# Attention scores in a four-layer kernel: one f32 product replaced by three f32r products on split queries and keys

## The chip, the cores and the metric

The kernel runs on one core of a Trainium2 chip. The metric is the device time of one launch in microseconds. The profile shows one execution; its engines are TensorE (PE, with its weight loads as PEld), VectorE (DVE), ScalarE (ACT), GpSimd (POOL) and SyncE (SP), which issues most of the transfers.

## What the reference computes

Four layers with residuals over x (4 x 512 x 512): a routed expert layer with four experts chosen by token, a routed layer with eight experts of which two are taken per token, a cross-attention with eight heads, and a dense layer with a small routed low-rank part. The change is in the third:

```python
qh = q.reshape(B, h, dq, Lq)          # q: layernorm(x), 64 rows a head
kh = k.reshape(B, h, dq, Lk)          # k = v = ctx_2048
qk = jnp.einsum('bhdq,bhdl->bhql', qh, kh) * scale
sm = jax.nn.softmax(qk, axis=-1)
ret = jnp.einsum('bhql,bhdl->bhdq', sm, vh)
...
x = x + jnp.tanh(g_xattn[1]) * _L1_xattn_ref(_layernorm(x, axis=-1), ctx_2048, ctx_2048, L1_xattn_gamma)
```

A head's queries and keys are 64 rows of x and of the context, with 512 columns; the scores are 512 x 512 a head, the contraction runs over the 64 rows.

## The kernel before

The program is written by hand, engine by engine: each engine has its own instruction list, and semaphores set the order between them. x stays in SBUF as 16 tiles of 128 rows (`xs`). One tile holds two heads, in the lower and the upper 64 partitions (`head(r)`).

The attention goes over the 16 tiles. A tile has four blocks of 128 query columns, so there are 64 steps, numbered `8 * k + u`; a step handles one block for both heads. The first 8 steps are written out, those in the middle are loops over `k` with `u` from 0 to 7, and the last 8 are written out with the beginning of the dense layer between them. In step u TensorE does `transposed(u)` (the transposes of the probabilities, line 1348), `score(u + 2)` (line 1532, one f32 matmul of 64 x 512 a head), once per tile `factors` (line 1566), and `values(u - 1)` (line 1553). VectorE takes the row maxima (`score_max`) and copies one head's transposes, ScalarE exponentiates and copies the other head's.

`score` waits, once a tile, for the keys' transfer (`k_raw`) and for the queries (`xq_ready`). The queries of a tile are one ScalarE activation (`query`, line 793: x times rstd plus shift). rstd and shift come from GpSimd (`query_scale`), which follows VectorE's statistics (`query_stats`, `query_mean`). The statistics need the second layer's result in x: GpSimd issues two indirect transfers a tile that add rows to `xs` (`first`, `second`, line 539); `second(t)` waits until `first(t)` has landed.

GpSimd's list in this stage: `first(0)`, `first(1)`, `second(0)`, `second(1)`, `query_scale(0)`, `query_scale(1)`, `first(2)`, `first(3)`, `second(2)`, the split of one half of the dense layer's weights (`w_lo`, line 630), and then for each tile t `query_scale(t + 2)`, `first(t + 4)`, `second(t + 3)` and `add_attention(t - 1)` (line 618), which adds an earlier tile's output to x. SyncE loads the keys of tile t + 2 (`attend`) once all scores of tile t are done, into one of two buffers.

The other layers' products are already made as three f32r products of a high and a low part (`three`, line 1357); the attention's are f32.

Of the kernel before, what the change touches and what calls it, by code (L numbers as in the profile page):

```python
# [21 lines left out]
F32R = mybir.dt.float32r  # L22
# [78 lines left out]
def program(nc, x, tok, ctx, ctxT, small, gw, w1T, b1, w2T, wall, bw, out):  # L101
    outer = ExitStack()
    with outer:
        def sb(stack, name, shape, dt=F32):
            return stack.enter_context(nc.sbuf_tensor(name, shape, dt))

        def sem(name):
# [163 lines left out]
        lowT_lo = sb(first_part, "lowT_lo", [P, P], F32R)  # L271
        res = sb(first_part, "res", [P, 2 * D])
        xq = sb(attention, "xq", [P, 2 * D])
        negm = sb(attention, "negm", [P, RING])
        prob = sb(attention, "prob", [P, RING * S])
        pT = sb(attention, "pT", [P, RING * S])
# [40 lines left out]
        hT_ones = sem("hT_ones")  # L317
        k_raw, v_raw = ([sem(f"{n}{i}") for i in range(2)] for n in ("k_raw", "v_raw"))
        xq_ready, q_stats, q_shift = map(sem, ("xq_ready", "q_stats", "q_shift"))
        s_score, pT_ready, av_ready, inv_psum = (  # L320
            [sem(f"{n}{r}") for r in range(2)] for n in ("s_score", "pT_ready", "av_ready", "inv_psum"))
        s_max, s_exp, pT_psum, s_sum, s_inv, inv_done, av_done, x_added = map(sem, (
# [15 lines left out]
        def buf(tensor, b, n=D):  # L338
            return tensor[:, b * n:(b + 1) * n]
# [50 lines left out]
        @engines.sync  # L390
        def _(sp):
            for n in L:
                for b in range(2):
                    sp.sem_inc(n.stored[b], 16)
            sp.dma_start(tok_i[:, :], tok).then_inc(s_tok, 16)
            for e in range(E1):
                sp.dma_start(buf(craw, e, KT * S), ctxT[:, e * KT * S:(e + 1) * KT * S]).then_inc(s_c[e], 16)
                if e == 0:
                    sp.dma_start(sm[:, :], small).then_inc(s_small, 16)
                    sp.dma_start(gws[:, :], gw).then_inc(s_gw, 16)  # L400
            def store(y_dram, n, t):
                sp.wait_ge(n.y_copied, t.i + 2)
                sp.dma_start(y_dram[rows(t.i), :], buf(ysb, t.b)).then_inc(n.stored[t.b], 16)


            def eighth(dst, src, n, k, done):
                sp.dma_start(dst[:, bass.ds(k * (n // 8), n // 8)], src[:, bass.ds(k * (n // 8), n // 8)]).then_inc(done, 16)

            assert NT1 // 2 >= 8 and TT % 8 == 0
            with sp.Fori(0, 8) as k:  # L410
                store(y1_dram, L1, tile(k, 0))
                eighth(w1, w1T, E2 * KT * H2, k, s_w1)
                store(y1_dram, L1, tile(k, 1))
                eighth(w2, w2T, EARLY * HT * D, k, s_w2)
                n = TT // 8
                sp.dma_start(xs[:, bass.ds(k * (n * D), n * D)].rearrange("p (t d) -> p t d", t=n),
                             x[bass.ds(k * (n * P), n * P), :].rearrange("(t p) d -> p t d", p=P)).then_inc(s_x, 16)
            for i in range(16, NT1):
                store(y1_dram, L1, tile(0, i))


            for j in range(G4):
                sp.wait_ge(comb1[j], 16 * (TT // G4))

            def store_four(g):
                n = G4 * P
                sp.dma_start(xn_dram[g * n:(g + 1) * n, :].rearrange("(t p) d -> p t d", p=P),
                             buf(xn4, g, G4 * D).rearrange("p (t d) -> p t d", t=G4)).then_inc(xn4_stored[g], 16)

            sp.wait_ge(xn4_first, G4)  # L430
            store_four(0)
            for g in range(1, TT // G4):
                sp.wait_ge(xn4_ready, G4 * g)
                store_four(g)


            sp.wait_ge(L1.y_ready, NT1)
            sp.dma_start(w2[:, EARLY * HT * D:], w2T[:, EARLY * HT * D:]).then_inc(s_w2, 16)
            sp.dma_start(b1s[:, :], b1).then_inc(s_b1, 16)

            def keys(t):
                sp.dma_start(buf(kraw, t.b), ctx[rows(t.i), :]).then_inc(k_raw[t.b], 16)

            def values(t):
                sp.dma_start(buf(vraw, t.b, KT * P), ctxT[:, bass.ds(t.i * (KT * P), KT * P)]).then_inc(v_raw[t.b], 16)

            sp.wait_ge(tab_done, 2)
            for c in range(2):
                sp.wait_ge(L2.gathered[c], 16)
            for c in range(2):  # L450
                keys(tile(0, c))
                values(tile(0, c))
            with sp.Fori(0, NT2 // 2) as k:
                for c in range(2):
                    store(y2_dram, L2, tile(k, c))

            store(y2_dram, L2, tile(0, NT2 - 1))

            sp.wait_ge(w1_lo_pool, 3 * NT2)
            sp.wait_ge(w1_lo_done, NT2)  # L460
            sp.dma_start(bws[0:LR + 1, :], bw).then_inc(s_bw, 16)
            sp.dma_start(wraw[:, w_half(0)], wall[:, w_half(0)]).then_inc(s_wall[0], 16)
            for c in range(2):
                sp.wait_ge(comb2[c], 32)
            sp.dma_start(wraw[:, w_half(1)], wall[:, w_half(1)]).then_inc(s_wall[1], 16)

            def attend(t):

                n = tile(t.k, t.c + 2)
                for r in range(2):  # L470
                    sp.wait_ge(s_score[r], KT * (t.i + 1))
                keys(n)
                for r in range(2):
                    sp.wait_ge(av_ready[r], KT * (t.i + 1))
                values(n)

            with sp.Fori(0, TT // 2 - 1) as k:
                for c in range(2):
                    attend(tile(k, c))

            for c in range(2):
                sp.sem_inc(res_stored[c], 16)
            with sp.Fori(0, TT // 2) as k:
                for c in range(2):
                    t = tile(k, c)
                    sp.wait_ge(res_ready, t.i + 1)
                    sp.dma_start(out[rows(t.i), :], buf(res, c)).then_inc(res_stored[c], 16)
            for c in range(2):
                sp.wait_ge(res_stored[c], 16 + 16 * (TT // 2))
# [3 lines left out]
        def _(pool):  # L493
# [113 lines left out]
            def query_scale(t):  # L607

                n = NT1 + TT + t + 1
                inverse_deviation(slice(t % 2, t % 2 + 1), stats_ready, rstd_ready, n, DH ** -0.5)  # L610
                pool.wait_ge(rstd_ready, 2 + NT1 + t + 1)
                shift_of(t % 2).then_inc(q_shift, 1)

            def add_attention(t):

                pool.wait_ge(av_done, t + 1)
                x_t = xs[:, t * D:(t + 1) * D]
                pool.tensor_tensor(x_t, x_t, buf(av, t % 2), ALU.add).then_inc(x_added, 1)
# [4 lines left out]
            second(1)  # L623
            query_scale(0)
            query_scale(1)
            first(2)
            first(3)
            second(2)
            pool.wait_ge(w_hi_done, 3)
            pool.tensor_tensor(w_lo[:, w_half(1)], wraw[:, w_half(1)], f32(w_hi[:, w_half(1)]), ALU.subtract).then_inc(w_lo_done, 1)  # L630
            for t in range(TT):
                if t + 2 < TT:
                    query_scale(t + 2)
                first(t + 4)
                second(t + 3)
                if 1 <= t < TT - 1:
                    add_attention(t - 1)
# [12 lines left out]
        def _(sc):  # L650
# [137 lines left out]
            def query(t):  # L788
                sc.wait_ge(q_shift, t.i + 1)
                if t.c >= 2:  # L790
                    for r in range(2):
                        sc.wait_ge(s_score[r], KT * (t.i - 1))
                sc.activation(buf(xq, t.b), xtile(t.i), ACT.Identity, scale=rstd[:, t.b:t.b + 1],  # L793
                              bias=shift[:, t.b:t.b + 1]).then_inc(xq_ready, 1)

            def exponent(k, u, r):
                n, m = 16 * k + 2 * u + r, 2 * u + r
# [105 lines left out]
        def _(v):  # L903
# [289 lines left out]
            def query_mean(t):  # L1193
                v.wait_ge(q_stats, t.i + 1)
                if t.c >= 2:
                    v.wait_ge(xq_ready, t.i - 1)
                v.sem_inc(stats_seen, 1)
                v.bn_aggr(mv[:, 2 * t.b:2 * t.b + 2], st[:, 6 * t.b:6 * t.b + 6]).then_inc(stats_ready, 1)  # L1198

# [145 lines left out]
        def _(pe):  # L1345
# [179 lines left out]
            def score(k, u):  # L1525

                t, i = tile(k, u // KT), u % KT
                if i == 0:
                    pe.wait_ge(k_raw[t.b], 16 * (t.r + 1))
                    pe.wait_ge(xq_ready, t.i + 1)  # L1530
                for r in range(2):
                    pe.matmul(score_bank(u, r), xq[head(r), t.b * D + i * P:t.b * D + (i + 1) * P],  # L1532
                              kraw[head(r), t.b * D:(t.b + 1) * D], start=True, stop=True).then_inc(s_score[r], 1)

            def transposed(k, u, r):
                pe.wait_ge(s_exp, 16 * k + (2 * u + r + 1))
# [172 lines left out]
```

## Time and profile before

| what | value |
|---|---|
| median of the three runs | 770.99 us |
| lowest run | 769.06 us |
| the profiled execution, whole | 771.17 us |
| its span, first to last instruction | 769.4 us |
| busy in the span: PE, DVE, ACT, POOL | 666.9, 508.2, 425.6, 337.1 us |
| mean granted TensorE clock | 0.949 |
| attention, first to last score group | 455.1 to 664.7 us |

One of the three runs took 1681.57 us; the median is not moved by it. Times in the rows below are microseconds from the span's start. The whole execution is 1.8 us longer than the span.

### The profile page before, as it was taken

How to read it: one execution, taken by the hardware profiler on the slowest of the kernel's cores; microseconds unless marked ns; L12 is line 12 of the kernel's file. 1: busy time of each engine (PE TensorE's matmuls, PEld its weight loads, DVE VectorE, ACT ScalarE, POOL GpSimd, SP SyncE). 2: the span in 40 equal slices, each digit the busy share in tenths (PEclk: the TensorE clock that was granted, in tenths of full speed). 3: DMA queues.
4: the chain of work that ended last, by engine and by line, in shares of the span. 5: the costliest groups of instructions: out<-in, count | busy, mean ns of one | idle time of the engine just before them, and what ended most of it. 6: DMA issues, size and time to landing. Idle time of an engine off the chain costs nothing.

```text
span 769.4 us, 15635 instructions
## 1 busy us (share of the span) xinstructions
PE 666.9 (87%) x4359; PEld 503.4 (65%) x4360; DVE 508.2 (66%) x975; ACT 425.6 (55%) x886; POOL 337.1 (44%) x396
## 2 busy tenths in 40 slices
PE   2499999948349999999999639999999999978997
PEld 2388888735247777777777516666666666656775
DVE  8545454327856888888888636767677776655653
ACT  4133333314657787788787446766767667642320
POOL 4422222058176777777777254534434341132200
PEclk9999999969759999999999959999999999989999
DMA  5156666459573233223233264343434331000112
GB/s 220 55 174 210 222 209 221 137 87 141 204 258 123 87 105 109 93 98 109 88 102 109 74 124 91 67 86 70 82 80 82 82 68 42 2 0 29 55 55 83
DMA packets 35102, 83.42 MB, mean 108 GB/s; under 512 B 4413, under 2 KB 4413, under 8 KB 34302
## 3 DMA queue, kind: packets, MB, share of 16 engines
q1 hardware_dynamic: 23518, 55.24, 21.1%
q0 software_dynamic: 11552, 27.79, 17.7%
q8 instruction: 15, 0.25, 0.1%
q14 instruction: 17, 0.14, 0.1%
HBM read 59.43 MB, written 23.59 MB: 108 GB/s over the span
## 4 chain that ended last, share of the span: by engine, by line
PE 72%; DVE 9%; POOL 5%; DMA 5%; issue 5%; ACT 2%; DVEq 0%; ACTq 0%; POOLq 0%; SPq 0%
PE bank L1357 37%; PE bank L1348 12%; PE bank L1532 8%; PE bank L1553 8%; PE bank L1509 4%; DMA xs<-y_dram,row 3%; POOL xs L539 3%; PE bank L1566 2%; POOL id L375 1%; PE bank L1483 1%; DVE hT_lo L1158 1%; DVE st L954 1%; DVE from_e L935 1%; DVE c_lo L367 1%; DMA xg<-x_in,tab 1%
## 5 line engine op out<-in xcount | busy, mean ns | idle before, releaser
L579 POOL TENSOR_TENSOR w_lo<-w,w_hi 128x352 fp32r<-128x352 f32 x117 | 107.3, 946 | 50.5 <-ACT w_hi L742 50.4
L804 ACT ACTIVATE prob<-bank,negm 128x512 f32<-128x512 f32 x128 | 87.8, 686 | 53.7 <-DVE negm L1203 52.3
L539 POOL DMA_INDIRECT xs<-y_dram,row x48 | 75.9, 1581 | 50.7 <-DMA y_dram<-ysb 35.7
L1203 DVE TENSOR_REDUCE negm<-bank 128x1 f32<-128x512 f32 x128 | 82.1, 683 | 11.9 <-PE bank L1532 11.1
L1532 PE MATMUL bank<-kraw,xq 64*128 64x512 f32 x256 | 73.8, 655 | 16.7 <-ACT xq L793 16.7
L518 POOL TENSOR_SCALAR ve<-mv 128x1 f32<-128x1 f32 x51 | 9.7, 189 | 166.4 <-DVE mv L1198 101.7
L742 ACT ACTIVATE w_hi<-w 128x704 fp32r x78 | 61.7, 793 | 34.6 <-PE bank L1357 28.6
L1553 PEld LDWEIGHTS bank<-pT,vraw 128*64 128x64 f32 x1024 | 55.5, 137 | 35.2 <-ACT pT L811 22.0
L1209 DVE COPY pT<-bank 128x512 f32<-128x512 f32 x64 | 44.2, 690 | 48.2 <-PE bank L1348 47.3
L1348 PE MATMUL bank<-ident,prob 128*128 128x128 f32 x512 | 70.2, 280 | 1.7 <-ACT pT L811 1.1
L1553 PE MATMUL bank<-pT,vraw 128*64 128x128 f32 x1024 | 69.2, 277 | 0.0
L1348 PEld LDWEIGHTS bank<-ident,prob 128*128 128x128 f32 x512 | 54.8, 140 | 15.0 <-issue 11.0
L1357 PE MATMUL bank<-w_hi,x2T_hi 128*128 128x352 f32 x156 | 54.4, 349 | 1.4 <-DVE x2T_lo L1134 1.4
L523 POOL DMA_INDIRECT xg<-x_in,tab x19 | 21.8, 1145 | 75.2 <-DVE xn L959 71.7
L1145 DVE TENSOR_TENSOR w_lo<-w,w_hi 128x512 fp32r<-128x512 f32 x78 | 50.0, 679 | 1.4 <-ACT w_hi L748 1.4
L1357 PE MATMUL bank<-w_hi,x2T_lo 128*128 128x352 f32 x156 | 50.9, 326 | 0.0
L1357 PE MATMUL bank<-w_lo,x2T_hi 128*128 128x352 f32 x156 | 50.8, 326 | 0.0
L1140 DVE TENSOR_TENSOR w_lo<-w,w_hi 128x352 fp32r<-128x352 f32 x39 | 46.6, 1196 | 3.1 <-ACT w_hi L742 3.1
L748 ACT ACTIVATE w_hi<-w 128x512 fp32r x78 | 46.7, 624 | 2.1
L523 POOL DMA_INDIRECT xg<-xn_dram,tab x39 | 41.7, 1068 | 10.5 <-DVE grow L1129 4.8
L1011 DVE TENSOR_TENSOR aT_lo<-bank,aT_hi 128x512 fp32r<-128x512 f32 x19 | 13.1, 692 | 47.1 <-ACT aT_hi L674 47.1
L811 ACT ACTIVATE pT<-bank 128x512 f32<-128x512 f32 x64 | 38.1, 595 | 11.2 <-PE bank L1348 10.6
(239 smaller groups left out, 1659.8 us busy)
## 6 DMA issues: line engine op xcount, KB each, us to landing
y_dram<-ysb SPq DMA_DIRECT2D x58, 256.0 KB, 2.0
w<-w1T_in SPq DMA_DIRECT2D x8, 704.0 KB, 4.5
craw<-ctxT_in SPq DMA_DIRECT2D x4, 1024.0 KB, 8.5
xs<-x_in SPq DMA_DIRECT2D x8, 512.0 KB, 5.1
xn_dram<-xn SPq DMA_DIRECT2D x4, 1024.0 KB, 4.9
kraw<-ctx_in SPq DMA_DIRECT2D x16, 256.0 KB, 2.6
vraw<-ctxT_in SPq DMA_DIRECT2D x16, 256.0 KB, 2.7
out<-res SPq DMA_DIRECT2D x16, 256.0 KB, 2.0
```

The lines of the kernel that those rows point to most:

```text
L523: pool.indirect_dma_start(out=buf(xg, b), out_offset=None, in_=src, in_offset=bass.IndirectOffsetOnAxis(ap=table[:, i:i + 1], axis=0)).the ...
L539: pool.indirect_dma_start(out=xs[:, t * D:(t + 1) * D], out_offset=None, in_=y_dram, in_offset=bass.IndirectOffsetOnAxis(ap=row, axis=0), ...
L579: pool.tensor_tensor(buf(w1_lo, i, H2), first_weights(e, i), f32(buf(w1_hi, i, H2)), ALU.subtract).then_inc(w1_lo_pool, 1)
L742: sc.activation(w1_hi[:, i * H2:(i + 2) * H2], first_weights(e, i, 2), copy).then_inc(w1_hi_done, 1)
L748: sc.activation(buf(w2_hi, i), second_weights(e, i), copy).then_inc(w2_hi_done, 1)
L804: sc.activation(prob[:, j * S:(j + 1) * S], score_bank(u, r), ACT.Exp, bias=negm[:, j:j + 1], accum_out=esum[:, i:i + 1]).then_inc(s_exp, 1)
L1145: v.tensor_tensor(buf(w2_lo, i), second_weights(e, i), f32(buf(w2_hi, i)), ALU.subtract).then_inc(w2_lo_done, 1)
L1203: v.tensor_reduce(negm[:, m % RING:m % RING + 1], score_bank(u, r), X, ALU.max, negate=True).then_inc(s_max, 1)
L1348: ins = pe.transpose(dst[:, i * P:(i + 1) * P], src[:, i * P:(i + 1) * P], ident[:, :])
L1357: ins = pe.matmul(dst, a, b, start=start and n == 1, stop=stop and n == 3 * len(pairs))
L1532: pe.matmul(score_bank(u, r), xq[head(r), t.b * D + i * P:t.b * D + (i + 1) * P], kraw[head(r), t.b * D:(t.b + 1) * D], start=True, stop=T ...
L1553: ins = pe.matmul(bank[6 + t.b][head(r), q * P:(q + 1) * P], vraw[:, v:v + DH], pT_of(u, r)[:, i * P:(i + 1) * P], start=i == 0, stop=i == ...
```

## The change

The scores of a head are made as three f32r products that add up in the same bank: high queries with high keys, high queries with low keys, low queries with high keys. ScalarE computes the queries twice, once into an f32r tile (`xq_hi`) and once in f32 (`xq`). GpSimd makes the rest: `split_queries` subtracts for `xq_lo`, `split_keys` casts the keys to `k_hi` and subtracts for `k_lo`. Both stand in GpSimd's list for tile 0 behind `query_scale(1)`, and for tile t + 1 at the head of the loop body of tile t. TensorE waits for `k_split` and `q_split` where it waited for `k_raw` and `xq_ready`; SyncE's transfer of the next keys waits for `k_split` where it waited for the scores.

```diff
+        xq_hi = sb(attention, "xq_hi", [P, 2 * D], F32R)
+        xq_lo = sb(attention, "xq_lo", [P, 2 * D], F32R)
+        k_hi = sb(attention, "k_hi", [P, 2 * D], F32R)
+        k_lo = sb(attention, "k_lo", [P, 2 * D], F32R)
...
             def attend(t):
                 n = tile(t.k, t.c + 2)
-                for r in range(2):
-                    sp.wait_ge(s_score[r], KT * (t.i + 1))
+                sp.wait_ge(k_split, 2 * (t.i + 1))
                 keys(n)
...
+            def split_keys(t):
+                raw, hi, lo = (buf(z, t % 2) for z in (kraw, k_hi, k_lo))
+                pool.wait_ge(k_raw[t % 2], 16 * (t // 2 + 1))
+                if t >= 2:
+                    for r in range(2):
+                        pool.wait_ge(s_score[r], KT * (t - 1))
+                pool.tensor_copy(hi, raw).then_inc(k_split, 1)
+                pool.wait_ge(k_split, 2 * t + 1)
+                pool.tensor_tensor(lo, raw, f32(hi), ALU.subtract).then_inc(k_split, 1)
+
+            def split_queries(t):
+                pool.wait_ge(xq_ready, 2 * (t + 1))
+                if t >= 2:
+                    for r in range(2):
+                        pool.wait_ge(s_score[r], KT * (t - 1))
+                pool.tensor_tensor(buf(xq_lo, t % 2), buf(xq, t % 2), f32(buf(xq_hi, t % 2)), ALU.subtract).then_inc(q_split, 1)
...
             query_scale(0)
             query_scale(1)
+            split_keys(0)
+            split_queries(0)
             first(2)
             first(3)
             second(2)
...
             for t in range(TT):
+                if t + 1 < TT:
+                    split_keys(t + 1)
+                    split_queries(t + 1)
                 if t + 2 < TT:
                     query_scale(t + 2)
...
-                sc.activation(buf(xq, t.b), xtile(t.i), ACT.Identity, scale=rstd[:, t.b:t.b + 1],
-                              bias=shift[:, t.b:t.b + 1]).then_inc(xq_ready, 1)
+                    sc.wait_ge(q_split, t.i - 1)
+                for q in (xq_hi, xq):
+                    sc.activation(buf(q, t.b), xtile(t.i), ACT.Identity, scale=rstd[:, t.b:t.b + 1],
+                                  bias=shift[:, t.b:t.b + 1]).then_inc(xq_ready, 1)
...
-                    pe.wait_ge(k_raw[t.b], 16 * (t.r + 1))
-                    pe.wait_ge(xq_ready, t.i + 1)
-                for r in range(2):
-                    pe.matmul(score_bank(u, r), xq[head(r), t.b * D + i * P:t.b * D + (i + 1) * P],
-                              kraw[head(r), t.b * D:(t.b + 1) * D], start=True, stop=True).then_inc(s_score[r], 1)
+                    pe.wait_ge(k_split, 2 * (t.i + 1))
+                    pe.wait_ge(q_split, t.i + 1)
+                for n, (q, key) in enumerate(((xq_hi, k_hi), (xq_hi, k_lo), (xq_lo, k_hi))):
+                    for r in range(2):
+                        ins = pe.matmul(score_bank(u, r), q[head(r), t.b * D + i * P:t.b * D + (i + 1) * P],
+                                        key[head(r), t.b * D:(t.b + 1) * D], start=n == 0, stop=n == 2)
+                        if n == 2:
+                            ins.then_inc(s_score[r], 1)
```

GpSimd's list at the beginning of the attention, before: `ve`, `rstd` and `shift` are a tile's query_scale, a DMA of `xs` is one of the row transfers, `w_lo` the dense layer's weights.

```order
L605 TENSOR_SCALAR shift<-mv,rstd 128x1
L539 DMA xs<-y_dram,row 128x512 x3
L630 TENSOR_TENSOR w_lo<-wraw,w_hi 128x1168
L518 TENSOR_SCALAR ve<-mv 128x1
L520 TENSOR_TENSOR rstd<-ve,mhalf 128x1
L605 TENSOR_SCALAR shift<-mv,rstd 128x1
L539 DMA xs<-y_dram,row 128x512 x2
```

The same place after:

```order
L609 TENSOR_SCALAR shift<-mv,rstd 128x1
L625 CAST k_hi<-kraw 128x512
L627 TENSOR_TENSOR k_lo<-kraw,k_hi 128x512
L635 TENSOR_TENSOR xq_lo<-xq,xq_hi 128x512
L543 DMA xs<-y_dram,row 128x512 x3
L655 TENSOR_TENSOR w_lo<-wraw,w_hi 128x1168
L625 CAST k_hi<-kraw 128x512
L627 TENSOR_TENSOR k_lo<-kraw,k_hi 128x512
L635 TENSOR_TENSOR xq_lo<-xq,xq_hi 128x512
L522 TENSOR_SCALAR ve<-mv 128x1
```

Tile 0's three split instructions now stand ahead of the three transfers, and tile 1's three behind the dense weights and ahead of query_scale(2).

TensorE's list in one of the written-out steps, before: `prob` is transposed, `kraw` and `xq` make the scores, `pT` and `vraw` the values.

```order
L1553 MATMUL bank<-pT,vraw 64x128 x8
L1348 MATMUL bank<-ident,prob 128x128 x8
L1532 MATMUL bank<-kraw,xq 128x512 x2
L1553 MATMUL bank<-pT,vraw 64x128 x8
L1348 MATMUL bank<-ident,prob 128x128 x8
```

And after:

```order
L1586 MATMUL bank<-pT,vraw 64x128 x8
L1378 MATMUL bank<-ident,prob 128x128 x8
L1563 MATMUL bank<-k_hi,xq_hi 128x512 x2
L1563 MATMUL bank<-k_lo,xq_hi 128x512 x2
L1563 MATMUL bank<-k_hi,xq_lo 128x512 x2
L1586 MATMUL bank<-pT,vraw 64x128 x8
L1378 MATMUL bank<-ident,prob 128x128 x8
```

The two score matmuls, one a head, have become six, with the two heads taking turns; the neighbours are the same.

## Rows read from the trace of the kernel before

**Rows 1.** Busy time by stretch: start:end, length, each engine's busy us, PEclk the granted clock.
```profile
526.70:540.00 13.30, 13.30 (x130) 8.91 (x130) 9.44 (x17) 9.22 (x23) 5.60 (x7) 1.00 0.44 80
```

**Rows 2.** The chain that ended last, in the attention: start, us until the next piece, what.
```profile
629.98 1.06 PE bank L1532 x4
...
643.28 1.06 PE bank L1532 x4
644.34 1.02 PE bank L1553 x16
645.36 1.02 PE bank L1348 x8
```

**Rows 3.** Products of 512 columns: line 1532, its timeline, chain and timeline of line 1357.
```profile
L1532 PE MATMUL bank<-kraw,xq x256: 589/693/1217, 455.1 to 664.1; 64*128 64x512 f32 x128
...
526.62 0.70 PE L1532 MATMUL bank<-kraw,xq 64*128 64x512 f32 x2
...
742.44 3.49 PE bank L1357 x15
...
744.37 0.40 PE L1357 MATMUL bank<-w_hi,xfT_hi 128*128 128x512 f32 x1
744.61 0.40 PE L1357 MATMUL bank<-w_lo,xfT_hi 128*128 128x512 f32 x1
```

**Rows 4.** GpSimd: ns min/median/max of line 618, and two memsets (busy us, mean ns).
```profile
L618 POOL TENSOR_TENSOR xs<-xs,av x16: 1270/1887/1901, 485.8 to 697.3; 128x512 f32<-128x512 f32 x16
...
L500 POOL MEMSET ones<- 128x128 f32 x1 | 0.2, 199 | 0.0
...
L499 POOL MEMSET mhalf<- 128x8 f32 x1 | 0.1, 99 | 0.0
```

**Rows 5.** Timeline where the attention begins.
```profile
455.07 3.78 PE L1532 MATMUL bank<-kraw,xq 64*128 64x512 f32 x8 [16.72 <-ACT xq L793]
455.96 0.27 POOL L605 TENSOR_SCALAR shift<-mv,rstd 128x1 f32<-128x1 f32 x1
456.39 1.63 POOL L539 DMA_INDIRECT xs<-y_dram,row  x1 [0.16 <-issue]
...
461.48 1.55 POOL L539 DMA_INDIRECT xs<-y_dram,row  x1 [1.59 <-DMA xs<-y_dram,row]
462.47 3.27 POOL L630 TENSOR_TENSOR w_lo<-wraw,w_hi 128x1168 fp32r<-128x1168 f32 x1
...
465.94 1.13 PE L1532 MATMUL bank<-kraw,xq 64*128 64x512 f32 x4
466.42 0.69 DVE L1191 BATCH_NORM_STATS2 st<-xs 128x6 f32<-128x512 f32 x1 [2.62 <-DMA xs<-y_dram,row]
...
469.15 1.23 PE L1348 MATMUL bank<-ident,prob 128*128 128x128 f32 x8 [1.06 <-ACT pT L811]
...
470.31 1.13 PE L1532 MATMUL bank<-kraw,xq 64*128 64x512 f32 x4
```

**Rows 6.** Timeline of one tile in the middle of the attention, all engines.
```profile
527.52 0.81 ACT L793 ACTIVATE xq<-xs,shift,rstd 128x512 f32 x1
...
530.84 0.68 ACT L804 ACTIVATE prob<-bank,negm 128x512 f32<-128x512 f32 x1
...
532.68 1.09 PE L1348 MATMUL bank<-ident,prob 128*128 128x128 f32 x8
...
533.70 1.13 PE L1532 MATMUL bank<-kraw,xq 64*128 64x512 f32 x4
...
534.42 0.17 DVE L1198 BATCH_NORM_AGGREGATE mv<-st 128x2 f32<-128x6 f32 x1
...
537.98 1.57 POOL L539 DMA_INDIRECT xs<-y_dram,row  x1 [0.30 <-issue]
538.96 1.90 POOL L618 TENSOR_TENSOR xs<-xs,av 128x512 f32<-128x512 f32 x1
```

**Rows 7.** Busy time and granted clock late, where f32r products of 512 columns run.
```profile
678.70:684.20 5.50, 5.42 (x14) 3.18 (x15) 0.80 (x3) 0.81 (x1) 2.86 (x6) 0.50 0.00 0
```

More of the change, by code:

```diff
@@ L319, in program @@
         xq_ready, q_stats, q_shift = map(sem, ("xq_ready", "q_stats", "q_shift"))
+        k_split, q_split = map(sem, ("k_split", "q_split"))
         s_score, pT_ready, av_ready, inv_psum = (
@@ L1195, in query_mean @@
                 if t.c >= 2:
-                    v.wait_ge(xq_ready, t.i - 1)
+                    v.wait_ge(xq_ready, 2 * (t.i - 1))
                 v.sem_inc(stats_seen, 1)
```

## The prediction

> **What bounds the kernel now.** I read the busy times by stretch first: in one query tile of the attention, from 526.7 to 540.0 us, TensorE is busy for all of its 13.30 us at the full granted clock (1.00, the level of 2.4 GHz), while VectorE has 9.44, ScalarE 9.22 and GpSimd 5.60 [rows 1]. The reader is to see that three engines have room and one has none. Then the chain of work that ended last: in the attention it is TensorE alone, with the score products of line 1532 in it, and from one tile's first score group to the next tile's are 643.28 - 629.98 = 13.30 us, and a score group lasts 644.34 - 643.28 = 1.06 [rows 2]. So in steady attention whatever a score group loses shortens the kernel one for one, as long as the other engines keep up. Only the beginning of the stage (up to about 469) is bound by something else.
>
> **What the change takes away: f32 passes.** Each of the two heads' f32 products runs as two recorded passes of 0.69 and 0.59 us [rows 3]. The two heads run side by side: their first passes both fit into 0.70 us. A recorded f32r product of 512 columns lasts 0.39 to 0.40, but a stream of them advances 3.49 / 15 = 0.233 us each [rows 3]; so about 0.395 - 0.233 = 0.162 of a record is fill and drain, and an f32 pass streams for 0.589 - 0.162 = 0.427. Two passes are 0.854, and the remaining 1.06 - 0.854 = 0.206 of the group is the first weight load and the drain when the shape changes. I leave that 0.206 as it is.
>
> **What it adds on TensorE.** Three f32r products for each head. If the two heads run side by side as the f32 ones do, the group lasts 3 x 0.233 + 0.206 = 0.905 and saves 0.155 us. The trace has no f32r product on half the rows; the nearest rows from below are half an f32 pass, 0.427 / 2 = 0.213 (group 0.845, saving 0.215), and from above the 0.24 to which the f32r steps in a stream scatter (saving 0.134), or no overlap at all, which is a rival below. I take 0.155, because 0.233 is f32r itself. The Trainium skill ("TensorE: Matmul & The Clock Gate", Part 2, back-to-back issue gap) gives a matmul of 512 columns about 216 ns start to start at the full clock; by that the group would be 0.854, the saving 0.206 and the time 764.4 us. The row shows 0.233 for f32r, so the row is used.
>
> There are 64 score groups. The first five stand in the beginning, priced apart; 59 are left: 59 x 0.155 = 9.1 us gained, if nothing else becomes late.
>
> **What it adds on GpSimd.** Per tile a cast of the keys, a subtraction for k_lo and one for xq_lo, each 128 x 512. A subtraction: GpSimd's add of exactly that shape takes 1.27 alone [rows 4]; its median of 1.89 comes where it is recorded from under the tail of a transfer's issue (538.96 to 540.86, the issue until 539.55) [rows 6]. From above: w_lo, 1168 columns with an f32r result, took 3.27, which is 1.43 for 512 [rows 5]. I take 1.3. The cast is in no row: the nearest are a memset of 128 columns in 0.20 us (0.8 ns a column against one of 8 columns in 0.10, so about 0.5 for 512) from below [rows 4], and the two-input 1.3 from above. I take 0.7, nearer to the memset, since one operand is read. With 0.1 for the hand-over inside split_keys, one tile costs 0.7 + 0.1 + 1.3 + 1.3 = 3.4 us (3.1 to 4.3). The Trainium skill ("GPSIMD Engine Reference", section 4.1) calls one-input operations there roughly line-rate, at a clock of 1.2 GHz; as an estimate that is 512 / 1.2 = 0.43 us for the cast, and the sum would end at 766.9. No row here shows it.
>
> **Is that hidden in the steady stage?** In the loop the splits stand ahead of query_scale, the two row transfers and add_attention in GpSimd's queue. The chain that ends in the next tile's xq_lo begins with the statistics at 534.42; add_attention then ends at 538.96 + 1.90 = 540.86 [rows 6]. The splits behind it end at 540.9 + 3.4 = 544.3 (545.2 at the upper costs). TensorE asks for them at the next tile's first score group, at 533.70 + 13.30 [rows 2, 6], less four savings, 546.4. So 2.1 us of room, 1.2 at worst: I cost it at nothing, the cover is the 13 us of TensorE work, and it is thin. ScalarE's second activation of 0.81 behind the one at 527.52 [rows 6] pushes that tile's next exponent back by 0.8; ScalarE has 13.30 - 9.22 = 4.1 us idle per tile [rows 1], and the last exponent ahead of the transposes of 532.68 ends at 530.84 + 0.68 = 531.5 [rows 6], so 1.2 us of room take the 0.8. The keys' transfer now waits for split_keys instead of the last scores, so it goes out earlier; it was never late. VectorE gets no instruction.
>
> **What it adds at the beginning, in the open.** Before, the first score group starts at 455.07, released by the first xq [rows 5]. Now TensorE waits for k_split and q_split, and GpSimd reaches these only behind query_scale(1), whose shift ends at 455.96 + 0.27 = 456.23 [rows 5]: 456.3 + 3.4 = 459.7. So the first scores start about 4.7 us late. Behind the splits GpSimd issues the transfers first(2), first(3) and second(2): the first moves from 456.39 to 459.8. second(2) waits for it to land and moves from 461.48 to 459.8 + 5.1 = 464.9 [rows 5]. Then w_lo, whose end moves from 465.74 (462.47 + 3.27) to 469.2, and only then split_keys(1) and split_queries(1): 469.2 + 0.1 + 3.4 = 472.7. TensorE wants them for score group 4, which started at 465.94 and now starts at about 472.8, 6.9 us late. Part of that is given back: before, TensorE stalled right behind it, because VectorE was held at 466.42 for second(2)'s landing (2.62 idle), and the transposes came only at 469.15 [rows 5]. Now that landing, at 464.9 + 5.0 = 469.9, lies under the longer wait. After group 4 come the values and the transposes without a stall, 1.02 each (645.36 - 644.34 and 533.70 - 532.68) [rows 2, 6]: group 5 starts at 472.8 + 0.9 + 2.04 = 475.7 instead of 470.31 [rows 5]. The beginning costs 5.4 us. With the lower GpSimd costs it is 5.4 - 2 x 0.3 = 4.8, with the upper ones 5.4 + 2 x 0.9 = 7.2.
>
> **The sum.** Against the profiled execution: 771.17 us (span 769.4 and 1.8 around it), close to the median of 770.99. 771.17 + 5.4 - 9.1 = **767.5 us**. The cheap end: 771.17 + 4.8 - 59 x 0.215 = 763.3. The dear end: 771.17 + 7.2 - 59 x 0.134 = 770.5. One thing more can be lost: TensorE now stands still for some 3 us ahead of group 4. Later, behind pauses of TensorE, the granted clock stands at 0.50 from 678.7 to 684.2, and 14 products, 12 of them f32r of 512 columns, fill 5.42 us [rows 7] where 12 x 0.233 = 2.8 would nearly do. A fall of that kind costs about 2.6 us.
>
> **Rivals.** *The row halves do not overlap in f32r (slower).* Place: the score group. Then it lasts 6 x 0.233 + 0.206 = 1.60, 0.54 more than now; times 59 is 32, and with the beginning 771.2 + 32 + 5.4 = 808 us. It decides from two products side by side taking more than 1.06 - 0.206 = 0.854 for three pairs, 0.285 a pair. For it: no row shows f32r on half the rows. Against: the f32 passes on the same halves, from the same partitions into the same two banks, overlap fully. *GpSimd becomes the pace.* If the three new operations each take the 1.9 of add_attention's median, one tile's splits are 5.8 and end at 540.9 + 5.8 = 546.7, 0.3 behind TensorE, and the beginning costs 5.4 + 2 x 2.4 = 10.2; the time is 771.2 + 10.2 - 9.1 + 13 x 0.3 = 776. Against: 1.27 where the operation stands alone. The room of 2.1 us speaks against it too. The Trainium skill ("GPSIMD Engine Reference", section 4.1) advises VectorE for elementwise work, since GpSimd is about half as fast on two inputs; that rule points to this rival. *The change doesn't do what it says:* f32r on half the rows is run at the f32 price; then a group is 6 x 0.427 + 0.206 = 2.77 with overlap, and 59 x 1.71 = 101 us are lost, 878 us. The 0.233 of line 1357 speaks against it.
>
> **How the numbers follow.** Forecast 74%, between 763 and 773 with the clock's loss. Halves one after the other 10% (808). GpSimd as the pace 8% (776, more if it is worse). f32r at the f32 price 2% (878). Not named 6%, half of it on the faster side. The range reaches from 762 to 778: the cheap end with a little scatter (the runs of before lie 2 us apart), and the dear end with the clock's loss and most of the second rival. About 2% is what a measurement of this kernel tells from no change, so faster is below 755.6 and slower above 786.6. Faster: the whole gain with no cost at the beginning, 59 x 0.215 = 12.7, would not reach it; 3%. Slower: 10 + 2 + 2 = 14%. The rest, 83%, is the same.
>
> **What would show it.** In the profile after: score groups of six records 0.90 us apart from the next group's start, a tile of 13.30 - 0.62 = 12.7 us, the granted clock still 1.00 there; the first scores at about 459.8; a wait of TensorE for xq_lo ahead of group 4, near 472.8, and no such wait later; the cast near 0.7 and the subtractions near 1.3; the end of the attention some 4 us earlier. It is wrong if score groups take 1.6 us, if TensorE waits for GpSimd once per tile, or if the beginning hides its splits.

## The result, and the profile after

The changed kernel takes 767.65 us (median of 18 runs, 764.62 to 769.98) against 771.25 for the kernel before (18 runs, of which two took 1099.88 and 1681.57, which hardly moves the median). The ratio is 0.9954, with a 95% interval from 0.9941 to 0.9968: half a per cent faster, and inside the 2% that counted as the same. The profiled execution took 765.89 us, its span is 764.1 us. That is 1.76 below the median, while the profiled execution of before, 771.17, stands at its median; the difference matters in the account below.

The busy time by stretch shows one tile in the steady attention, and then the stretch from the sixth score group to the last one. The two last rows are the wait of TensorE near 470 us and what follows it.

```profile
520.28:532.93 12.65, 12.65 (x138) 9.66 (x137) 9.30 (x17) 9.86 (x24) 8.61 (x10) 1.00 0.44 83
...
475.63:659.33 183.70, 183.70 (x1982) 140.46 (x1981) 135.70 (x244) 140.51 (x334) 113.39 (x120) 1.00 0.38 75
469.60:472.70 3.10, 0.05 (x3) 0.04 (x2) 2.57 (x5) 1.26 (x4) 2.86 (x3) 1.00 0.00 0
472.70:475.60 2.90, 2.90 (x30) 2.21 (x30) 1.29 (x2) 1.76 (x6) 2.47 (x4) 1.00 0.00 0
```

Of the kernel before, the same view from its sixth score group to its last one:

```profile
470.31:663.60 193.29, 193.29 (x1866) 129.67 (x1865) 136.64 (x244) 134.21 (x321) 71.42 (x78) 1.00 0.36 71
```

A tile takes 12.65 us where it took 13.30 [rows 1]. TensorE is still the engine without room, at the same granted clock. Over the 58 groups between the two marks the kernel gained 193.29 - 183.70 = 9.59 us, 0.165 a group. GpSimd went from 71.42 to 113.39 busy, and TensorE did not stop for it once.

The chain that ended last (start, us until the next piece) shows where the 0.165 comes from:

```profile
637.07 0.89 PE bank L1563 x6
637.96 1.02 PE bank L1586 x16
638.98 1.02 PE bank L1378 x8
640.00 0.89 PE bank L1563 x6
```

Values and transposes still take 1.02 each; the score group went from 1.06 [rows 2] to 0.89. The timeline of a tile in the middle, with the score group, the GpSimd operations and the next tile's first group:

```profile
524.03 0.17 DVE L1228 BATCH_NORM_AGGREGATE mv<-st 128x2 f32<-128x6 f32 x1
...
528.58 1.90 POOL L641 TENSOR_TENSOR xs<-xs,av 128x512 f32<-128x512 f32 x1
...
529.11 0.50 PE L1563 MATMUL bank<-k_hi,xq_hi 64*128 64x512 f32 x2
...
529.45 0.40 PE L1563 MATMUL bank<-k_lo,xq_hi 64*128 64x512 f32 x2
...
529.68 0.40 PE L1563 MATMUL bank<-k_hi,xq_lo 64*128 64x512 f32 x2
529.80 1.23 POOL L625 CAST k_hi<-kraw 128x512 fp32r<-128x512 f32 x1
...
530.01 1.09 PE L1599 MATMUL bank<-ident,inv 128*64 128x128 f32 x16
...
532.34 1.29 POOL L635 TENSOR_TENSOR xq_lo<-xq,xq_hi 128x512 fp32r<-128x512 f32 x1
```

The six products of a group come as three pairs, one product of each head in a pair, and the next work starts 0.90 after the first pair. GpSimd begins the splits behind `add_attention`, which ends at 530.48, and ends them at 532.34 + 1.29 = 533.63. That is 3.15 us. The next tile's scores begin with the second group behind the factors: TensorE asks for the result at 535.87, one group after the one that starts at 532.93, so 2.24 us of room are left.

What each split costs, and how often TensorE stopped for the last of them (durations in ns: smallest, median, largest; then us and times):

```profile
L625 POOL CAST k_hi<-kraw x16: 610/1220/1253, 456.5 to 640.7; 128x512 fp32r<-128x512 f32 x16
...
L627 POOL TENSOR_TENSOR k_lo<-kraw,k_hi x16: 1261/1277/1289, 457.2 to 641.4; 128x512 fp32r<-128x512 f32 x16
...
L635 POOL TENSOR_TENSOR xq_lo<-xq,xq_hi x16: 1257/1282/1295, 458.5 to 645.6; 128x512 fp32r<-128x512 f32 x16
...
  POOL xq_lo L635: 24.1, 2
```

Two stops, 24.1 us together, both at the beginning (21.06 and 3.05 below). The cast's median of 1.22 holds the tail of the operation in front of it: at 529.80 it is recorded while `add_attention` still runs to 530.48. Alone it takes 0.61.

The beginning of the attention, to be laid beside [rows 5]:

```profile
456.54 0.61 POOL L625 CAST k_hi<-kraw 128x512 fp32r<-128x512 f32 x1
...
458.46 1.26 POOL L635 TENSOR_TENSOR xq_lo<-xq,xq_hi 128x512 fp32r<-128x512 f32 x1
...
459.87 0.80 PE L1563 MATMUL bank<-k_hi,xq_hi 64*128 64x512 f32 x2 [21.06 <-POOL xq_lo L635]
459.89 1.64 POOL L543 DMA_INDIRECT xs<-y_dram,row  x1 [0.17 <-issue]
...
465.17 1.55 POOL L543 DMA_INDIRECT xs<-y_dram,row  x1 [1.78 <-DMA xs<-y_dram,row]
...
466.16 3.27 POOL L655 TENSOR_TENSOR w_lo<-wraw,w_hi 128x1168 fp32r<-128x1168 f32 x1
...
470.12 0.69 DVE L1221 BATCH_NORM_STATS2 st<-xs 128x6 f32<-128x512 f32 x1 [2.53 <-DMA xs<-y_dram,row]
...
471.29 1.26 POOL L635 TENSOR_TENSOR xq_lo<-xq,xq_hi 128x512 fp32r<-128x512 f32 x1
...
472.69 0.50 PE L1563 MATMUL bank<-k_hi,xq_hi 64*128 64x512 f32 x2 [3.05 <-POOL xq_lo L635]
...
475.63 0.50 PE L1563 MATMUL bank<-k_hi,xq_hi 64*128 64x512 f32 x2
```

The first scores wait for tile 0's split, group 4 waits for tile 1's, and group 5 comes at 475.63 where it came at 470.31 [rows 5]: 5.32 us later. Of this, 0.46 was there before the change could act: `first(0)`, up to which the two programs do the same work, is issued at 441.92 where it was at 441.46. Counted from there the beginning costs 4.86. At the last score group the sum is 5.32 - 9.59 = -4.27.

### The profile page after: what moved, and what is told of

It is laid out like the page before. It is cut to its first block, busy times and chain, and to the rows that moved or that the text cites. A ratio compares the mean times of both kernels' runs of the same rounds, so it can differ in the third digit from the quotient of the medians.

```text
span 764.1 us, 15996 instructions
## 1 busy us (share of the span) xinstructions
PE 656.1 (86%) x4487; PEld 516.7 (68%) x4488; DVE 507.4 (66%) x975; ACT 433.8 (57%) x902; POOL 386.9 (51%) x444
## 4 chain that ended last, share of the span: by engine, by line
PE 73%; DVE 9%; POOL 7%; DMA 5%; issue 4%; ACT 2%; DVEq 0%; ACTq 0%; POOLq 0%; SPq 0%
PE bank L1387 38%; PE bank L1378 12%; PE bank L1586 8%; PE bank L1563 7%; PE bank L1539 4%; POOL xs L543 3%; DMA xs<-y_dram,row 3%; PE bank L1599 2%; POOL id L380 1%; PE bank L1513 1%; DVE hT_lo L1188 1%; DVE st L984 1%; DVE from_e L965 1%; DVE c_lo L372 1%; DMA xg<-x_in,tab 1%
## 5 line engine op out<-in xcount | busy, mean ns | idle before, releaser
L1563 PE MATMUL bank<-k_hi,xq_hi 64*128 64x512 f32 x128 | 32.4, 502 | 24.1 <-POOL xq_lo L635 24.1
L1164 DVE TENSOR_TENSOR x2T_lo<-bank,x2T_hi 128x512 fp32r<-128x512 f32 x39 | 27.0, 692 | 25.7 <-ACT x2T_hi L780 25.7
```

The lines of the kernel that those rows point to most:

```text
L1563: ins = pe.matmul(score_bank(u, r), q[head(r), t.b * D + i * P:t.b * D + (i + 1) * P], key[head(r), t.b * D:(t.b + 1) * D], start=n == 0, ...
```

## The experiments

**The splits alone.** GpSimd and ScalarE make every split, TensorE keeps the old f32 product of `xq` and `kraw` but waits for the splits, and SyncE waits for the scores as before; no result of a split is used.

```diff
-                for n, (q, key) in enumerate(((xq_hi, k_hi), (xq_hi, k_lo), (xq_lo, k_hi))):
...
+                for r in range(2):
+                    pe.matmul(score_bank(u, r), xq[head(r), t.b * D + i * P:t.b * D + (i + 1) * P],
+                              kraw[head(r), t.b * D:(t.b + 1) * D], start=True, stop=True).then_inc(s_score[r], 1)
```

> All splits on ScalarE and GpSimd and TensorE's waits for them stay, but the scores are the old f32 product of the unsplit queries and keys, and the keys' transfer waits for the scores as before; the split tiles are written and not read. Theory (5.3 us are paid at the beginning and 9.5 are gained in the score groups): the whole price and none of the gain, 771.25 + 5.3 = 776.5 us, with a tile of 13.30 us. Rival (the splits are hidden and the gain is only what the total shows): 771.3.

Measured: 777.40 us against 771.26, ratio 1.0080 (1.0058 to 1.0102). By stretch, from the sixth score group to the last one, then TensorE's wait for the split of tile 1, then part of what followed:

```profile
477.09:670.38 193.29, 193.29 (x1866) 129.68 (x1865) 138.35 (x244) 141.66 (x334) 111.45 (x119) 1.00 0.36 71
469.70:472.40 2.70, 0.03 (x1) 0.01 (x1) 2.57 (x5) 1.38 (x4) 2.54 (x4) 1.00 0.18 57
473.60:475.40 1.80, 1.80 (x17) 1.55 (x16) 1.29 (x2) 0.78 (x2) 1.62 (x1) 0.50 0.00 0
```

193.29 to the hundredth: the steady stage pays nothing for 40 us more of GpSimd. All of the 6.1 us is the beginning, where group 5 comes 477.09 - 470.31 = 6.78 late. The 5.3 expected here lacked what the last row shows: in this execution the granted clock did fall to 0.50 behind the wait. The change takes 777.40 - 767.65 = 9.75 us less than this kernel. That is not a second measurement of the 9.59: in the two profiles the last score groups lie 670.38 - 659.33 = 11.05 apart, of which 1.46 is the beginning (477.09 for 475.63).

**One row half.** Both heads' products read the lower 64 partitions, so the upper head's scores are made from the lower head's data.

```diff
-                        ins = pe.matmul(score_bank(u, r), q[head(r), t.b * D + i * P:t.b * D + (i + 1) * P],
-                                        key[head(r), t.b * D:(t.b + 1) * D], start=n == 0, stop=n == 2)
+                        ins = pe.matmul(score_bank(u, r), q[head(0), t.b * D + i * P:t.b * D + (i + 1) * P],
+                                        key[head(0), t.b * D:(t.b + 1) * D], start=n == 0, stop=n == 2)
```

> Both heads' products read the lower 64 rows, so that no two of a group can stand on different row halves; the upper head's scores are computed from the lower head's queries and keys (this part of the computation is changed). Number, size and kind of the products stay. With the heads in turn the products of the two heads still ran side by side (that expectation of 795 us fell), so the order doesn't show what overlap is worth; this does. Theory (the overlap of the row halves makes the group short): 6 x 0.233 + 0.206 = 1.60 us a group, 0.70 more, 59 x 0.70 = 41, so about 809 us. Rival (an f32r product of 64 rows is short by itself): 767.6.

Measured: 813.09 us against 771.97, ratio 1.0533 (1.0513 to 1.0554). Its timeline, TensorE alone:

```profile
520.29 0.73 PE L1563 MATMUL bank<-k_hi,xq_hi 64*128 64x512 f32 x2
520.85 0.62 PE L1563 MATMUL bank<-k_lo,xq_hi 64*128 64x512 f32 x2
521.32 0.63 PE L1563 MATMUL bank<-k_hi,xq_lo 64*128 64x512 f32 x2
521.87 1.09 PE L1586 MATMUL bank<-pT,vraw 128*64 128x128 f32 x16
```

The same six products take 1.58 us on one half and 0.90 on two; the rival of the prediction had 1.60. The change lives on this overlap: without it the kernel is 41 us slower than before. The Trainium skill ("TensorEngine Tiling (Array Packing)", Key Properties) says that tiles work independently, and its table under Theoretical Speedup allows up to twice the speed at 64 rows; the trace agrees, with 1.58 / 0.90 = 1.76 for a whole group.

**Does their order matter?** The lower head's three products first, then the upper head's three.

```diff
-                for n, (q, key) in enumerate(((xq_hi, k_hi), (xq_hi, k_lo), (xq_lo, k_hi))):
-                    for r in range(2):
+                for r in range(2):
+                    for n, (q, key) in enumerate(((xq_hi, k_hi), (xq_hi, k_lo), (xq_lo, k_hi))):
```

> The same six f32r score products, but the three of the lower head first and then the three of the upper head, instead of the heads taking turns. Theory (the gain is the two row halves running side by side, and products start in program order): only the third product of the lower head and the first of the upper one can overlap, so a group lasts 5 x 0.233 + 0.206 = 1.37 us instead of 0.90; 59 groups lose 0.47 each, about 28 us, so 795 us. Rival (f32r on half the rows is short by itself, whatever runs beside it): the group stays at 0.90 and the time at 767.6.

Measured: 766.37 us against 771.26, ratio 0.9937 (0.9918 to 0.9957), so no slower than the change itself. The theory fell. Its timeline:

```profile
522.54 0.50 PE L1563 MATMUL bank<-k_hi,xq_hi 64*128 64x512 f32 x2
522.88 0.40 PE L1563 MATMUL bank<-k_lo,xq_hi 64*128 64x512 f32 x2
523.11 0.40 PE L1563 MATMUL bank<-k_hi,xq_lo 64*128 64x512 f32 x2
523.44 1.09 PE L1586 MATMUL bank<-pT,vraw 128*64 128x128 f32 x16
```

The group is 0.90 long as before. The upper head's first product, fourth in the program, is recorded in the first pair, ahead of the lower head's second. In these records each half runs its own products in order, and the halves do not wait for each other. The beginning of this run is that of the change, and here the clock fell behind TensorE's wait:

```profile
473.23 0.50 PE L1563 MATMUL bank<-k_hi,xq_hi 64*128 64x512 f32 x2 [3.51 <-POOL xq_lo L635]
...
477.79 0.51 PE L1563 MATMUL bank<-k_hi,xq_hi 64*128 64x512 f32 x2
```

From group 4 to group 5 are 4.56 us, where the change's profile has 2.94 (472.69 to 475.63); the granted clock stood at 0.50 from 474.22 to 477.63.

**GpSimd made slower.** From tile 2 on, a cast and two subtractions more per tile, with the same operands.

```diff
...
+                    if t >= 1:
+                        again(t + 1)
                     split_keys(t + 1)
```

> From tile 2 on GpSimd makes a cast and two subtractions of the keys once more ahead of each tile's splits, 3.9 us more a tile, with hand-overs. Theory (the steady splits are hidden with 2.2 us of room): TensorE waits for xq_lo once a tile as long as the row transfers also stand in GpSimd's list, up to tile 12 or so, and a tile takes 13.5 to 13.6 us instead of 12.65; 0.9 x 12 is 11 us, so about 778 us. Rival (GpSimd has far more room, since its work is mostly waiting): 767.6. Rival (GpSimd is the pace already): the whole 3.9 shows per tile, 14 x 3.9 = 55 us more, 822.

Measured: 780.58 us against 771.26, ratio 1.0099 (1.0062 to 1.0136), 12.9 above the change; one of the four runs took 775.53, the others 780.2 to 781.0. From its timeline:

```profile
526.38 1.27 POOL L645 TENSOR_TENSOR xq_lo<-xq,xq_hi 128x512 fp32r<-128x512 f32 x1
...
527.79 0.50 PE L1575 MATMUL bank<-k_hi,xq_hi 64*128 64x512 f32 x2 [1.50 <-POOL xq_lo L645]
...
541.22 0.50 PE L1575 MATMUL bank<-k_hi,xq_hi 64*128 64x512 f32 x2
...
555.39 0.50 PE L1575 MATMUL bank<-k_hi,xq_hi 64*128 64x512 f32 x2 [1.47 <-POOL xq_lo L645]
```

The extra work is 4.0 us (520.45 to 524.46), more than the room of 2.24, and TensorE now waits for xq_lo in the middle of the attention. It does so ahead of every second tile, not of every one as expected: two tiles take 555.39 - 527.79 = 27.60 us, 13.8 each, for 13.5 to 13.6 expected. So less than 4.0 us of room is there, as the trace said, and a second set of splits turns the gain into a loss; the 2.24 itself stays a reading of one tile.

**One product of three.** Only high with high; the two products with low parts are left out, the splits stay.

```diff
...
+                for r in range(2):
+                    pe.matmul(score_bank(u, r), xq_hi[head(r), t.b * D + i * P:t.b * D + (i + 1) * P],
+                              k_hi[head(r), t.b * D:(t.b + 1) * D], start=True, stop=True).then_inc(s_score[r], 1)
```

> All splits are made and waited for, but only the product of the high queries with the high keys is computed; the two products with a low part are left out. Theory (TensorE still bounds the steady stage and each product of a group shows one for one): a group takes 0.905 - 0.466 = 0.44, a tile 10.8 us, 59 x 0.466 = 27 us less, 740 us. Rival (another engine is next: ScalarE has 10.0 us of work in a tile, VectorE 9.4, GpSimd 9.6 behind the statistics): a tile of 11.3 to 12 us and TensorE waiting, 747 to 757 us. Rival (the stage is not bound by the score groups at all): 767.6.

Measured: 750.08 us against 771.97, ratio 0.9707 (0.9684 to 0.9731). A tile of it by stretch:

```profile
518.27:529.74 11.47, 11.07 (x121) 8.46 (x120) 9.23 (x17) 9.77 (x26) 8.63 (x10) 1.00 0.47 94
```

A group is now about 0.43 (526.39 to 526.82), so four of them save 4 x 0.47 = 1.9 a tile, but the tile is only 12.65 - 11.47 = 1.18 shorter and TensorE stands 0.40 of it. The rival holds: not far below the change's 12.65 something else comes last. It is not an engine that is full: the chain that ended last leaves TensorE at 483.4, comes back at 579.4 and goes round a loop in between. One turn of it, without the small pieces:

```profile
524.05 1.62 POOL xs L543
...
525.98 5.22 DMA xs<-y_dram,row
...
535.38 1.64 POOL xs L543
```

GpSimd issues the row transfers, the second one lands, VectorE makes the statistics, GpSimd the next `query_scale`, and only then go out the next transfers: 524.05 to 535.38, 11.33 us a turn, beside a tile of 11.47. So by this trace the next limit is a loop of waits through several engines, with 9.77 the largest busy time of an engine other than TensorE. No run shortens the loop, so this stays a reading of one trace.

**Can the beginning be had for less?** The keys of tiles 0 and 1 are split where GpSimd waits for its transfers, and the queries of tile 1 ahead of `second(2)`.

```diff
             first(1)
+            split_keys(0)
             second(0)
             second(1)
+            split_keys(1)
...
             first(3)
+            split_queries(1)
             second(2)
```

> Only the order of GpSimd's list at the beginning is changed: the keys of tile 0 are split behind first(1), those of tile 1 behind second(1), where GpSimd waited for landings before; the queries of tile 0 directly behind query_scale(1), those of tile 1 ahead of second(2). Theory (the beginning costs 5.3 us because the splits stand in the open there): the first scores come at about 457.8 instead of 459.87, TensorE no longer waits ahead of group 4, and group 5 follows second(2)'s landing: 471.7 instead of 475.6, about 4 us earlier, so 763.6 us. Rival (the beginning is held by the row transfers, not by the splits): group 5 stays at 475 to 476 and the time at 767.6. Rival (GpSimd's idle time there is not free, and the early splits push the rows and the first queries back): 768 to 770.

Measured: 763.11 us against 771.26, ratio 0.9897 (0.9875 to 0.9920), for 763.6 expected. Its timeline:

```profile
445.24 1.67 DVE L1284 TENSOR_TENSOR w_lo<-wraw,w_hi 128x1168 fp32r<-128x1168 f32 x1 [1.63 <-ACT w_hi L866]
445.74 2.28 POOL L627 TENSOR_TENSOR k_lo<-kraw,k_hi 128x512 fp32r<-128x512 f32 x1
...
468.44 0.50 PE L1565 MATMUL bank<-k_hi,xq_hi 64*128 64x512 f32 x2
...
469.06 0.69 DVE L1223 BATCH_NORM_STATS2 st<-xs 128x6 f32<-128x512 f32 x1 [2.63 <-DMA xs<-y_dram,row]
```

Group 4 waits for no split any more, 4.25 us earlier than after the change (468.44 against 472.69). What was under that wait comes into the open: VectorE is held again until 469.06 for the landing of `second(2)`, as before the change [rows 5], and group 5 comes at 472.95, not at the expected 471.7. One of the early subtractions took 2.28 instead of 1.27, beside a subtraction of VectorE that took 1.67 where it took 1.38 in the kernel before.

The next version splits the same keys earlier still, between the second layer's last GpSimd work and its wait for that layer's result. The split buffers move beside `kraw`, where memory is free by then, and `first(2)` goes ahead of `query_scale(1)`.

```diff
+            split_keys(0)
+            split_keys(1)
             pool.wait_ge(L2.stored[0], 16 + 16 * ((NT2 + 1) // 2))
...
             query_scale(0)
+            first(2)
             query_scale(1)
-            split_keys(0)
             split_queries(0)
-            first(2)
             first(3)
+            split_queries(1)
             second(2)
```

> The keys of tiles 0 and 1 are split while GpSimd waits for the second layer's last rows (it stood idle for 12.6 us there), in tiles that don't share memory with that layer; first(2) is issued ahead of query_scale(1), the queries of tile 0 are split behind it, those of tile 1 ahead of second(2). Theory (the early splits were delayed by two-operand work of VectorE beside them, and then VectorE waited for second(2)'s landing): first scores at 458.4, second(2) lands near 465 instead of 469, group 5 at about 471 instead of 472.95 in the run with early splits; 761 us. Rival (what bounds the beginning now is the first queries, which come no earlier): as that run, 763. Rival (the splits slow VectorE's splits of the last second-layer tile): 764 or more.

Measured: 761.81 us against 771.97, ratio 0.9865 (0.9846 to 0.9884), about as forecast, and the lowest median of the study; against the version before it the intervals overlap. Its profiled execution took 764.44, 2.6 above the median; in it the clock stood at 0.50 until 469.0, after the change until 464.35. The rival of slower splits on VectorE shows in its trace, though not in its time: two subtractions of VectorE beside GpSimd's early k_lo took 2.79 us, where the same two took 1.28 in the kernel before.

Then one swap on top of it: tile 0's query split ahead of `query_scale(1)`.

```diff
             first(2)
-            query_scale(1)
             split_queries(0)
+            query_scale(1)
```

> On top of the version with the keys split in GpSimd's wait, tile 0's query split stands ahead of the second tile's query_scale. There GpSimd's query_scale(1) ran from 456.82 to 458.03 and the subtraction for xq_lo from 457.99 to 459.26, while the queries it reads were ready near 456.6 (ScalarE's two activations of 0.81 behind the shift that ended at 454.96). If the first scores wait for GpSimd's list alone, the subtraction now runs from 456.8 to 458.1, the first scores start near 458.2 instead of 459.40, and the whole is 1.2 us shorter: 760.6 against 761.8. Rival: the first score groups are paced by the half clock, the row maxima and the exponents, or the statistics wait for second(2)'s landing (here issued 1.2 us earlier or not at all earlier), and the time stays at 761.8; second rival: query_scale(1) 1.3 later makes the queries of tile 1 late for score group 4, near 471, 13 us after them, which is unlikely.

Measured: 765.99 us against 770.52, ratio 0.9936 (0.9919 to 0.9952), 4.2 slower than the version that it was to improve. The two were then run on one chip.

> The version with the keys split in GpSimd's wait once more, on one chip with the next kernel, since the query-split-first version was measured on another chip and 4.2 us slower than this one, though their programs differ only by the place of one subtraction. If the difference is the program's, this stays near 761.8 (ratio 0.9865); if it is the chip's or the program before the attention, it moves towards 766.

> The query-split-first version beside the one before it. In its first profile the second layer's end was already 2.1 us later (first(0) at 444.50 against 442.36), where the programs are the same; counted from there the first scores were 1.28 earlier (15.76 against 17.04 after first(0)), and the third score group came at the same 22.15, because ScalarE now makes tile 1's two query activations and a cast of dense weights ahead of the first exponents. If the attention alone counts, the two versions agree within 1 us on one chip (theory); if the moved subtraction costs by itself, this one stays 4 us slower (rival).

Measured, against 770.94 for both: 762.53 (0.9881, 0.9859 to 0.9904) without the swap and 763.94 (0.9906, 0.9890 to 0.9923) with it. Most of the 4.2 was not the program's: in the profiles of the first pair `first(0)` came 2.1 us later with the swap (444.50 for 442.36), in those of the second pair 2.2 us earlier (442.33 for 444.56), and up to there the two programs are the same. The swap brings nothing, and whether it costs 1.4 or nothing stays open. The timeline with the swap shows why the earlier scores are lost:

```profile
457.92 0.79 PE L1565 MATMUL bank<-k_hi,xq_hi 64*128 64x512 f32 x2 [18.69 <-POOL xq_lo L637]
...
460.53 1.16 ACT L866 ACTIVATE w_hi<-wraw 128x1168 fp32r<-128x1168 f32 x1
...
461.59 0.67 ACT L836 ACTIVATE prob<-bank,negm 128x512 f32<-128x512 f32 x1
```

The first scores start 15.59 us after `first(0)` (442.33) instead of 17.05 (444.56 to 461.61 in the run without the swap). But ScalarE now makes tile 1's queries and a cast of dense weights ahead of the first exponent, which comes 3.67 after the first scores instead of 2.38 (461.61 to 463.99).

## Why the prediction was right, and which steps were off

- **The score group.** 3 x 0.233 + 0.206 = 0.905 was forecast, 0.89 to 0.90 is in the chain; the tile 12.65 for 12.7. The fixed part stands at both ends: the pairs start at 529.11, 529.45 and 529.68, and the next work at 530.01. Leaving the 0.206 as it stood held in two more kernels: 1.58 for six steps (1.60) and 0.43 for one (0.44). By the 216 ns of the Trainium skill ("TensorE: Matmul & The Clock Gate", Part 2, back-to-back issue gap) a group would be 0.854; the pairs here start 0.23 apart (529.45 to 529.68), so the row was the better price.
- **The gain.** Forecast 9.1, too small by half a microsecond: 9.59 over 58 groups is 0.165 a group for 0.155, or 9.75 over 59. The 9.75 against the kernel that pays without using does not confirm it, since part of that is the beginning. The term that was mis-sized is the saving per group, by 0.01.
- **GpSimd's prices.** The cast was put at 0.7 and took 0.61; the subtractions at 1.3 and took 1.26 to 1.29; a tile's splits 3.15 for 3.4. The Trainium skill ("GPSIMD Engine Reference", section 4.1) has one-input work there at about line rate, an estimate of 0.43 for the cast; the measured 0.61 lies nearer to the bound taken from the memset.
- **Hidden in the steady stage.** Room of 2.1 was forecast, 2.24 is there, and the splits alone left 193.29 unchanged. The rival to which the advice of the Trainium skill ("GPSIMD Engine Reference", section 4.1) pointed did not come. It came, ahead of every second tile, when the splits were doubled.
- **The beginning.** First scores 459.8 (459.87), group 4 at 472.8 (472.69), group 5 at 475.7 (475.63), cost 5.4 (5.32). The path is the forecast one, but part of the closeness is luck: with 0.46 of lateness brought along from before the attention, the change itself cost 4.86, 0.5 less than forecast, as each set of splits took 3.1 us for 3.4 (456.61 to 459.72, 469.43 to 472.55). The second landing did come under the longer wait: 470.12 for 469.9.
- **The clock.** The loss of 2.6 us was held possible behind the wait ahead of group 4. The change's profiled execution shows none after 3.05 us of waiting. The four other profiles with this wait all show one: behind 2.69 us (the splits alone), 3.22 (one product), 3.51 (heads in turn) and 3.54 (GpSimd made slower). With heads in turn it costs 4.56 - 2.94 = 1.6, less than 2.6. So the profile of the change is the exception, and what decides it was not found.
- **The sum.** 767.5 stands beside 767.65, and that is luck in part. The terms were read from the profiled execution, which took 765.89, 1.6 less than forecast. In the profiled pair the difference is 5.28, of which 4.27 is there at the last score group, for 3.7 forecast. The other 1.0 lies behind it, 104.77 us for 105.80, in the dense layer that the change does not touch; there the granted clock at 0.50 lasted 3.41 us (675.98 to 679.39), where it lasted 6.83 before (677.61 to 684.44, of which [rows 7] is a part). It is not credited to the change. The median lies 1.76 above that execution. The time goes with the mean granted clock: the four runs up to 765.89 have 0.947 or 0.949, the other fourteen 0.940 to 0.945. A loss of clock ahead of group 5, 1.6 us as above, would account for most of the 1.76, but no other execution of the change was profiled, so this is not shown.

## What to carry over

Price a change of number format by the step from record to record of a stream that is already in the trace, and keep the group's fixed part as a term of its own; both held within some 2% over three kernels. Work on an idle engine is free only as long as its chain ends before the consumer asks, so read that end and that question from one tile, and look for the first tiles, where nothing hides it. When they are the whole price, move the preparation into a wait that exists: that more than doubled the gain here, from 3.6 us to between 8 and 10. And lay a profile's own time beside the median before its terms are added up: it is one execution, and here it was not a typical one.

## What the runs showed of the hardware

- Products on different row halves run side by side in both orders that were tried: three of one head and then three of the other still start in pairs, 0.90 us a group, where six on one half take 1.58. The Trainium skill ("TensorE: Matmul & The Clock Gate", Part 3, The mechanism) says that matmuls keep the program's order in start and end; the two differ here, and the measurement decides for this kernel.
- GpSimd and VectorE were both slower where subtractions of two tiles ran at the same time: 2.28 for 1.27 and 1.67 for 1.38 us with the early splits, 1.61 for 1.27 and 2.79 for 1.28 (two of VectorE's) with the keys split in the wait. The Trainium skill ("GPSIMD Engine Reference", section 1) says that their SBUF interfaces are shared, and the trace agrees; no run takes the cause apart.
- The granted clock fell from 1.00 to 0.50, the level of 1.2 GHz, behind TensorE's waits of 2.69, 3.22, 3.51 and 3.54 us, and in one profile stayed at 1.00 behind one of 3.05.
